# GpSimd's gathers in a graph layer take turns with VectorE's picks of the chunk before

### Which function is being tuned?

```python
h  = maximum(layernorm(x), 0)                                # x: (12500, 32)
xl = einsum('ni,nio->no', h, hetero_w[node_type]) + hetero_b[node_type]
ete = lrelu(edge_type_emb[edge_type])
eae = lrelu(edge_attr @ edge_attr_w)                         # (400000, 16)
alpha = lrelu(concat([xl[dst], xl[src], ete, eae]) @ att_w)  # one score per edge
alpha = exp(alpha - segment_max(alpha, dst)[dst])
alpha = alpha / (segment_sum(alpha, dst)[dst] + 1e-16)
msg = concat([xl[src], eae]) @ lin_w * alpha
out = x + segment_sum(msg, dst)
```

### Which lines change?

Before the gathers with t = 0, 8 and 16 of a chunk GpSimd now waits until VectorE has done 1, 3 and 5 picks of the chunk before. Chunk 0 has no such waits. For this, the first pass of GpSimd's loop is written out and the loop runs from 1. All other engines' programs are as before.

```diff
+TURN = 8
...
             pool.wait_ge(table_out, 16)
             pool.wait_ge(node_rows_out, 16)
-            with pool.Fori(0, ITERS) as i:
+            def gather_chunk(i, u, first):
+                pool.wait_ge(meta_in[u], (i + 1) * 16)
+                pool.sem_inc(gather_turns, 1)
+                for t in range(T - TS[u]):
+                    if not first and t % TURN == 0:
+                        pool.wait_ge(picked, count((i * U + u - 1) * PICKS + t // PICK_T + 1))
+                        pool.sem_inc(gather_turns, 1)
+                    nc.gpsimd.indirect_dma_start(
+                        gath[u][:, t, :], None, table_dram,
+                        bass.IndirectOffsetOnAxis(ap=meta_sb[u][:, t:t + 1], axis=0)).then_inc(gathered[u], 16)
+
+            for u in range(U):
+                gather_chunk(0, u, u == 0)
+            with pool.Fori(1, ITERS) as i:
                 for u in range(U):
-                    pool.wait_ge(meta_in[u], (i + 1) * 16)
-                    pool.sem_inc(gather_turns, 1)
-                    for t in range(T - TS[u]):
-                        nc.gpsimd.indirect_dma_start(
-                            gath[u][:, t, :], None, table_dram,
-                            bass.IndirectOffsetOnAxis(ap=meta_sb[u][:, t:t + 1], axis=0)).then_inc(gathered[u], 16)
+                    gather_chunk(i, u, False)
```

### What did one profiled run look like?

One profiled execution on the slowest core, in us unless ns is written; L12 is line 12 of the kernel. 1 busy time (PEld: TensorE's weight loads), 2 busy tenths in 40 slices (PEclk: granted clock), 3 DMA queues, 4 the chain that ended last, 5 costly groups with the idle time before them and its releaser, 6 DMA issues.

```text
span 4087.7 us, 64841 instructions
## 1 busy us (share of the span) xinstructions
PE 3076.8 (75%) x21563; PEld 1840.8 (45%) x21563; DVE 2531.8 (62%) x6672; ACT 878.5 (21%) x2080; POOL 3104.2 (76%) x2793
## 2 busy tenths in 40 slices
PE   5499877887787787887887887878878878878710
PEld 4255444444444444444444544444544544445410
DVE  5787566566565665665666656656656666666535
ACT  2132222222221221221222222222222222122100
POOL 0877777777777777777777777777777777777757
PEclk9699998998998898898998988988998988988855
DMA  5433223232232232232322322322323323223122
GB/s 164 119 89 78 60 62 74 61 67 68 61 75 61 61 76 60 61 75 60 69 67 60 76 60 60 76 60 60 76 61 70 66 60 73 63 60 75 27 59 71
DMA packets 187872, 284.25 MB, mean 70 GB/s; under 512 B 74957, under 2 KB 142783, under 8 KB 186753
## 3 DMA queue, kind: packets, MB, share of 16 engines
q1 hardware_dynamic: 72864, 159.20, 13.0%
q0 software_dynamic: 90368, 55.56, 12.5%
q10 hardware_dynamic: 24288, 64.79, 4.3%
HBM read 207.03 MB, written 72.29 MB: 68 GB/s over the span
## 4 chain that ended last, share of the span: by engine, by line
POOL 74%; issue 22%; PE 1%; DMA 1%; DVE 1%; SPq 0%; POOLq 0%; ACT 0%; ACTq 0%; DVEq 0%
POOL gath L481 71%; POOL hib L515 1%; PE ps_misc L645 1%; POOL hi_f L515 0%; POOL dst_f L515 0%; POOL node_buf L515 0%; DMA rlast_i<-row_last_in 0%; PE ps_misc L642 0%; DMA rows_dram<-rows 0%; DMA table_dram<-node_buf 0%; DMA tails<-rows_dram 0%; PE ps_attr L633 0%; SPq L386 0%; PE ps_pick L654 0%; DMA gath<-table_dram,meta 0%
## 5 line engine op out<-in xcount | busy, mean ns | idle before, releaser
L481 POOL DMA_INDIRECT gath<-table_dram,meta x2675 | 2993.7, 1119 | 912.0 <-issue 911.7
L678 PE MATMUL ps_misc<-parts,dst_f 128*128 128x462 bf16 x9450 | 2084.0, 382 | 50.1 <-DVE h L1042 41.7
L678 PEld LDWEIGHTS ps_misc<-parts,dst_f 128*128 128x128 bf16 x9450 | 949.3, 102 | 1073.3 <-issue 240.6
L1102 DVE TENSOR_TENSOR node_buf<-gath,ps_msg 128x495 f32<-128x495 f32 x125 | 83.7, 670 | 1126.0 <-DMA gath<-table_dram,meta 1126.0
L690 PE MATMUL ps_pick<-s_dst,onehot 122*128 122x128 bf16 x9375 | 639.1, 224 | 165.7 <-DVE dscore L1055 117.2
L690 PEld LDWEIGHTS ps_pick<-s_dst,onehot 122*128 122x128 bf16 x9375 | 570.5, 100 | 255.5 <-DVE dscore L1055 173.0
L1055 DVE TENSOR_REDUCE dscore<-ps_pick 128x4 f32<-128x512 f32 x875 | 531.1, 627 | 77.0 <-PE ps_pick L690 75.7
L575 ACT ACTIVATE wts<-args 128x50 f32<-128x50 f32 x125 | 30.7, 246 | 2420.4 <-DVE args L1126 2420.4
L734 PE MATMUL ps_msg<-hi_f 128*128 128x98 bf16 x625 | 61.8, 247 | 518.8 <-DVE node_buf L1104 518.8
L1021 DVE TENSOR_SCALAR dst_f<-dst_f,part_group 128x128 bf16<-128x128 f16 x1750 | 358.1, 282 | 1.3 <-DMA dst_f<-sel_code_dram 1.2
L1042 DVE TENSOR_TENSOR h<-ps_misc,sel_mask 128x462 f32<-128x462 f32 x450 | 285.7, 635 | 83.8 <-PE ps_misc L678 70.9
(11 more groups left out here) (230 smaller groups left out, 1344.6 us busy)
## 6 DMA issues: line engine op xcount, KB each, us to landing
hib<-digit_dram SPq DMA_DIRECT2D x125, 612.5 KB
rows_dram<-rows ACTq DMA_DIRECT2D x125, 437.5 KB, 5.5
gath<-table_dram,meta POOLq DMA_INDIRECT x2675
attr<-edge_attr_t_in SPq DMA_DIRECT2D x125, 200.0 KB, 5.1
dst_f<-sel_code_dram SPq DMA_DIRECT2D x125, 128.0 KB
hib<-digit_dram SPq DMA_DIRECT2D x250, 50.0 KB
rows_dram<-gath ACTq DMA_DIRECT2D x1, 8575.0 KB, 49.4
hib<-digit_dram SPq DMA_DIRECT2D x250, 25.0 KB
```

The lines of the kernel that those rows point to most:

```text
L481: nc.gpsimd.indirect_dma_start(gath[u][:, t, :], None, table_dram, bass.IndirectOffsetOnAxis(ap=meta_sb[u][:, t:t + 1], axis=0)).then_inc( ...
L678: last = nc.tensor.matmul(ps_sel[:, j % 2, 0:VW * GN], sel_onehot[:, g, j * P:(j + 1) * P], parts[:, k, g, :], start=(g == 0 and k == 0), ...
```

### How fast was the old version?

| | |
|---|---|
| time, median of 3 (range) | 4090.39 us (4087.92 to 4092.68) |
| the profiled execution: its time / span | 4089.58 us / 4087.7 us |
| TensorE (PE) busy | 3076.8 us, 75% |
| GpSimd (POOL) busy | 3104.2 us, 76% |
| VectorE (DVE) busy | 2531.8 us, 62% |
| ScalarE (ACT) busy | 878.5 us, 21% |
| chain that ended last | POOL 74%, issue 22%, PE 1%, DMA 1%, DVE 1% |
| first gather on GpSimd | at 100.73 us, after 97.20 us of idle time |
| last gathered rows added on VectorE | at 3910.7 us |
| VectorE's idle time before it adds gathered rows | 1126.0 us, put down to the gathers |
| mean granted TensorE clock | 0.881 of full speed |

### What did the forecast say?

The prediction took GpSimd's unbroken gathers to set the pace: 48 us of lead lost at the start, less 6 us returned, waits otherwise free, gave 4090 + 42 = 4132 us, range 4114 to 4160.

### What happened to the run time?

The edit cost 1.0% of the run time.

The kernel with the change takes 4131.11 us, median of 6 (4127.75 to 4134.75); before it takes 4091.44 us in the same series (4085.66 to 4092.93, 6 runs). The ratio is 1.0100, 95% interval 1.0087 to 1.0113, that is 39.7 us slower. The forecast was 4132 us. The profiled execution of the kernel after is the fastest seen of it: 4121.21 us, span 4119.3 us.

The account below looks back on a forecast made before the run.

Parts of the forecast that it names:

- The new waits never hold in the steady loop, and cost nothing: Steady loop: picks end well before the next chunk's gathers ask for them; three waits per chunk priced at nothing.
- GpSimd stands 44.5 us at the start: Before chunk 1's first gather, issued at 139.50 us before: GpSimd stands still until VectorE's first pick ends at 184.0 us.
- All of it lies on the chain that sets the end: GpSimd's unbroken run of gathers: the start's loss moves the kernel's end, 48 - 6 = 42 us.
- 34 gathers of the lead are lost, at 1.42 us each 48 us: Start: about 34 gathers no longer issued during the stand, priced at the steady 1.42 us each, 48 us.
- Some 6 us come back: Early loop, up to 400 us: VectorE's fast chunks, which slow GpSimd, are spread out; some 4 gathers, about 6 us, return.
- The sum, 42 us: Whole kernel: 48 us lost at the start less 6 us returned, added to 4090 us for 4132 us.
- The prediction's strongest case against itself: Gathers: a tenth of 480 us stretching goes, paying the loss, about 4084 us; chances faster 0.04, within 0.2% 0.05.

### Why was the prediction right?

**The main cause.** GpSimd issues 2675 gathers back to back and sets the end of the loop. Before the change it started them at 100.7 us, while VectorE was still preparing until about 183 us, and so was some two and a half chunks ahead (54 gathers issued by 184 us, at 21 or 22 a chunk) when VectorE began. The new wait in front of chunk 1's first gather makes it stand for 44.85 us, until VectorE's first pick. That one wait is the whole loss: with it alone, and the other 371 waits gone, the kernel takes 4131.4 us, as with the whole change (4131.1 us) and against 4092.2 us before. With the waits kept from chunk 10 on, 345 of 372, it takes 4092.2 us, as before.

**"The new waits never hold in the steady loop, and cost nothing": right.** VectorE needs a chunk's gathers right after that chunk's picks, and it waits for them in 117 of 125 chunks before and 124 after. When GpSimd asks for the picks of the preceding chunk, they are long done, from chunk 10 on by at least 11.2 us. The profile after has 26 gathers put down to picks: one waited 44.9 us, the other 25 had only the 0.30 us pause that every gather has. The steady rate was 706 gathers per 1000 us before and 707 after. In the profile after the sequencer of GpSimd does the arithmetic of the wait values in instructions of 32 and 46 ns, and no longer pause before the gathers shows for them: with 345 waits in the loop the pauses behind the first gather sum to 815.3 us, against 814.8 us with none.

**"GpSimd stands 44.5 us at the start": right.** Chunk 1's first gather went from 139.50 us to 184.39 us, after 44.85 us of idle time.

**"All of it lies on the chain that sets the end": right, and shown by its size.** A stand of 12.0 us costs 14 us (interval 8 to 18), one of 44 to 45 us costs 39 to 40 us, one of 69.2 us costs 59 us. That is what a serial engine without slack does. VectorE had been faster than GpSimd (its unhindered chunks early in the loop take 22 to 29 us, most of them about 23, while 21.4 gathers at 1.42 us take 30.4 us), so it used up GpSimd's lead over its first eight chunks and waited ever after; a lead spent at the start can't be made up.

**"34 gathers of the lead are lost, at 1.42 us each 48 us": right.** The stand itself is 44.85 us, but the delay against the kernel before rises to 49.3 us by gather 60 (the first gather is number 0). Before, gathers 21 to 59 ran mostly beside the preparation, and their time above 0.944 us each summed to 4.2 us. After, they ran beside the loop, and it summed to 8.6 us.

**"Some 6 us come back": right in kind, too small, and read at the wrong place.** The prediction read it mainly from 200 to 250 us, where GpSimd did 34 gathers instead of the 35.3 of the steady pace, and spoke of smaller gaps behind that. In that window the kernel after also does 34. The two windows behind it (before the change; length, then busy us and count of PE, PEld, DVE, ACT and POOL, then granted clock, DMA share, GB/s) show larger gaps:

```profile
250.00:300.00 50.00, 46.41 (x337) 27.86 (x336) 41.92 (x107) 14.70 (x33) 40.25 (x33) 1.00 0.32 77
300.00:400.00 100.00, 90.64 (x665) 54.98 (x665) 74.06 (x202) 25.94 (x66) 79.28 (x69) 0.95 0.33 77
```

They are 2.3 and 1.6 gathers short of the steady pace, so all three windows together are 5.2 gathers short, or 7.4 us, where the prediction counted some 4. The kernel after does 35 instead of 33 gathers from 250 to 300 us and 73 instead of 69 from 300 to 400 us, with VectorE busy 58.2 us instead of 74.1 us in the latter. By gather number the delay falls from 49.3 us at gather 60 to 37.4 us at gather 500, so 12 us came back, twice the 6 us of the sum. The gathers' own durations account for it: over gathers 60 to 499 the time above 0.944 us each sums to 72.5 us after and 84.4 us before. Set against the stand alone, from gather 21 on, the gain is 7.5 us (83.4 us after, 90.9 us before). With the one wait alone it was 5.0 us: 42.3 us of delay at gather 21, 37.3 us at gather 500.

**The sum, 42 us, is nearer to the medians' 39.7 us than its terms deserve.** At gather 500 both profiled executions with the stand are 37 us late, and by the end of the loop one is 32.1 us and the other 42.1 us late. What moves them by 5 us either way over the last 2174 gathers was not found, so that the forecast is within 2.3 us is in part luck. That it lies within the range (4114 to 4160 us) is not.

**What stretches the gathers** can be seen beside VectorE's instructions in the kernel before, in one place of the preparation and one of the steady loop (start, duration, engine and line):

```profile
107.43 1.79 DVE L926 TENSOR_SCALAR node_buf<-hi_f 128x3125 int32<-128x3125 int32 x1 [3.28 <-DMA dst_f<-dst_rows_in]
107.77 3.39 POOL L481 DMA_INDIRECT gath<-table_dram,meta  x1 [0.30 <-issue]
109.25 1.79 DVE L927 CAST onehot<-node_buf 128x3125 bf16<-128x3125 int32 x1
...
2005.40 0.94 POOL L481 DMA_INDIRECT gath<-table_dram,meta  x1 [0.30 <-issue]
...
2005.94 1.67 DVE L1141 TENSOR_TENSOR node_buf<-node_buf,wts 128x800 f32<-128x800 f32 x1
2006.65 1.62 POOL L481 DMA_INDIRECT gath<-table_dram,meta  x1 [0.30 <-issue]
...
2007.96 1.93 DVE L1148 TENSOR_TENSOR_SCAN sums<-keep,node_buf 128x858 f32<-128x858 f32 x1
2008.58 2.07 POOL L481 DMA_INDIRECT gath<-table_dram,meta  x1 [0.30 <-issue]
...
2010.95 0.94 POOL L481 DMA_INDIRECT gath<-table_dram,meta  x1 [0.30 <-issue]
```

A gather takes 0.94 us when undisturbed. In these rows it takes 1.6 to 3.4 us when it starts within one of VectorE's instructions. The Trainium skill, in "GPSIMD Engine Reference", section 1 (Specifications), says that GpSimd shares its SBUF interfaces with VectorE, and that contention comes with instructions in a 2-port mode or with two SBUF inputs. The trace agrees for L1141 and L1148, which have two SBUF inputs, and shows that it matters who starts first. After 200 us 124 gathers of the kernel before start while L1141 runs. They take 1.30 to 2.27 us, and all end about 0.67 us after L1141 does, early or late as they start in it. The 124 that start while L1148 runs end about 0.75 us after it. But 121 gathers start 0.2 to 0.9 us before L1141, are still running when it begins, and keep their 0.94 us. Instructions with one tensor input stretch gathers too, L926 and L927 above, and L1021 in the loop, within which 203 gathers start and take 1.51 us on average; no row shows in which mode these ran.

When VectorE is ahead of its steady pace, it puts more such instructions beside each gather: of gathers 60 to 499, 23 started within L1148 before, and 21 within the same instruction after. That this is where the time came back from is read from the traces and was not tested by a run of its own.

**The prediction's strongest case against itself** was that the turns would move GpSimd against VectorE's work and shorten the gathers in the steady loop. They don't, since no wait holds there: 785.16 us of busy time for 706 gathers before, 784.66 us for 707 after, in the same window.

### What carries over to other kernels?

Before adding a wait to the engine that sets the pace, ask when it first holds, not only whether it holds in the steady loop. Here a wait that is always met later cost its full stand once, because the engine used to run ahead while the others were preparing. A head start of the bounding engine is worth nearly its length to the end of the kernel. If such a wait is wanted, start it once the head start is used up. The trace before shows when that is: the last gather that GpSimd issued ahead of the pick that it would now have to wait for is chunk 7's first. Waits from chunk 10 on were free. To find what stretches a gather, look at what VectorE is running when the gather starts, not at all that overlaps it.

### What did the hardware show beyond that?

Waits that are already met cost GpSimd nothing that could be measured between gathers here: 345 of them, each with a semaphore increment and with register arithmetic for most of the values, left the pause at 0.30 us and the time at ratio 1.0000 (0.9990 to 1.0009). A gather was held up by a VectorE instruction within which it started, and not by one that started within it: 121 gathers that ran into the 128x800 multiplication (L1141) stayed at 0.94 us, 124 that started within it took 1.30 to 2.27 us. And the delay that a profile shows at the end of a loop isn't the effect of the change to within a few microseconds: two executions with the same 37 us at gather 500 ended the loop 32 and 42 us late.
